# Output projections inside the attention's end, the residual as a transpose, block waits reordered, and routing by batch with the affine folded into the router

**Trace summary.** The page is one execution under the profiler, slowest core; times in us unless marked ns, Lnnn a source line. Parts: engine busy times, 40 slices in busy tenths (PEclk is TensorE's granted clock), DMA queues, the critical chain, the costliest instruction groups (busy, mean ns, idle before and its releaser), DMA issues.

```text
span 1176.4 us, 27194 instructions
## 1 busy us (share of the span) xinstructions
PE 1064.2 (90%) x10235; PEld 855.2 (73%) x10360; DVE 702.1 (60%) x1371; ACT 766.8 (65%) x1433; POOL 625.3 (53%) x470
## 2 busy tenths in 40 slices
PE   2988999999999999989999899998529999999995
PEld 2546777777776777767777557656529999999995
DVE  6735656665665666646663206437567787878872
ACT  3446888888887888868884233252217778787872
POOL 3836777789999777857781000000024545454533
PEclk9998999999999999989999999998658999999998
DMA  8498777799789887887770000010365777878752
GB/s 261 138 401 314 254 258 262 262 331 333 277 264 297 306 312 256 276 289 258 256 252 2 1 0 1 1 36 1 119 206 183 233 236 223 248 214 252 206 141 27
DMA packets 107238, 240.72 MB, mean 205 GB/s; under 512 B 14848, under 2 KB 55808, under 8 KB 107136
## 3 DMA queue, kind: packets, MB, share of 16 engines
q1 hardware_dynamic: 96032, 222.57, 55.3%
q0 software_dynamic: 11104, 16.71, 6.9%
HBM read 218.20 MB, written 18.94 MB: 202 GB/s over the span
## 4 chain that ended last, share of the span: by engine, by line
PE 73%; POOL 10%; DVE 6%; issue 4%; DMA 4%; ACT 2%; SPq 0%; DVEq 0%; POOLq 0%; ACTq 0%
PE ps L1007 22%; PE ps L781 16%; PE ps L724 8%; PE ps L713 6%; POOL arena_b L537 6%; PE ps L879 5%; PE ps L886 3%; PE ps L706 3%; POOL arena_b L544 3%; PE ps L687 2%; PE ps L855 1%; POOL MN L488 1%; DMA k_parts<-arena_b 1%; PE ps L838 1%; DVE tail L1465 1%
## 5 line engine op out<-in xcount | busy, mean ns | idle before, releaser
L1423 DVE CUSTOM_DVE_ANT_0 arena_b<-ps,arena_b 128x1024 f32<-128x1024 f32 x256 | 304.1, 1223 | 212.4 <-PE ps L713 192.0
L1158 ACT ACTIVATE arena_pt<-ps 128x512 f32<-128x512 f32 x512 | 282.9, 599 | 71.4 <-PE ps L781 71.2
L537 POOL TENSOR_TENSOR arena_b<-arena_b,MN 128x1024 f32<-128x1024 f32 x128 | 274.1, 2141 | 13.5 <-DMA arena_b<-in_fside 11.9
L781 PE MATMUL ps<-consts,arena_b 128*128 128x128 f32 x2048 | 269.1, 279 | 0.6 <-POOL arena_b L544 0.6
L781 PEld LDWEIGHTS ps<-consts,arena_b 128*128 128x128 f32 x2048 | 226.2, 142 | 32.3 <-issue 26.8
L544 POOL TENSOR_SCALAR arena_b<-arena_b,rowmax 128x1024 f32<-128x1024 f32 x128 | 143.5, 1121 | 109.8 <-DVE rowmax L1423 109.3
L1144 ACT ACTIVATE arena_b<-arena_b,rowmax 128x512 f32<-128x512 f32 x256 | 186.3, 728 | 16.2 <-DVE rowmax L1423 16.2
L609 POOL DMA_INDIRECT out_rows<-ysb,ctxT x46 | 90.0, 1957 | 124.2 <-DVE ysb L1712 114.2
L724 PE MATMUL ps<-arena_pt,V 128*32 128x128 f32 x4096 | 139.0, 277 | 0.7 <-DVE ctxq L1410 0.7
L724 PEld LDWEIGHTS ps<-arena_pt,V 128*32 128x32 f32 x4096 | 104.7, 110 | 46.8 <-issue 46.4
L594 POOL DMA_DIRECT2D out_rows<-arena_qk x1 | 0.8, 794 | 222.0 <-ACT arena_pt L1227 222.0
(11 more groups left out here) (235 smaller groups left out, 1755.2 us busy)
## 6 DMA issues: line engine op xcount, KB each, us to landing
arena_b<-in_fside SPq DMA_DIRECT2D x256, 512.0 KB, 4.6
arena_b<-in_e_w SPq DMA_DIRECT2D x46, 1024.0 KB, 5.7
q_parts<-arena_b SPq DMA_DIRECT2D x8, 512.0 KB, 6.9
k_parts<-arena_b SPq DMA_DIRECT2D x8, 512.0 KB, 9.0
QF<-q_parts SPq DMA_DIRECT2D x8, 512.0 KB, 6.8
QF<-k_parts SPq DMA_DIRECT2D x8, 512.0 KB, 10.6
QF<-q_parts SPq DMA_DIRECT2D x16, 256.0 KB, 5.3
QF<-k_parts SPq DMA_DIRECT2D x16, 256.0 KB, 5.1
```

Of the source, the lines that this page charges most:

```text
L537: tt(SC[:, j, :], SC[:, j, :], m.rearrange("p a k -> p (a k)"), ALU.add).then_inc(masked, 1)
L781: last = pe.transpose(ps[:, 4 + g % TBANKS, t * P:(t + 1) * P], SC[:, j, half * BLK + t * P:half * BLK + (t + 1) * P], ident)
L1158: go(PT[:, e, r, half * BLK:(half + 1) * BLK], ps[:, 4 + (16 * i + 2 * j + half) % TBANKS, :], ACT.Exp, scale=-1.0).then_inc(exp_done, 1)
L1423: v.tensor_tensor_reduce(out=SC[:, j, :], in0=ps[:, 2 * (j % 2):2 * (j % 2) + 2, :].rearrange("p a k -> p (a k)"), in1=SC[:, j, :], scale= ...
```

**Timings so far.**

| what | value |
|---|---|
| median of 3 executions | 1177.95 us (1176.52 to 1182.12) |
| the profiled execution | 1178.27 us, its span 1176.4 us |
| busy share of the span | TensorE 90%, ScalarE 65%, VectorE 60%, GpSimd 53% |
| 640 to 800 us of the span | TensorE 151.0 us busy of 160, granted clock 0.91, then 1.00 |
| 820 to 860 us of the span | TensorE 20.1 us busy of 40, VectorE 27.0, granted clock 0.59 |

**Computes.**

```python
x = x + (ctx @ Wo + bo)                       # ctx: 16 heads, masked and biased softmax
h = _ln(x) * g2 + beta2
x = x + _gelu2(h @ W1 + b1) @ W2 + b2         # 256 -> 1024 -> 256
...
hidden = gelu(x @ down_W.T + down_b)          # 256 -> 64
hidden = hidden @ expert_W[id].T + expert_b[id] + domain_emb[id]
x = _ln(hidden @ up_W.T + up_b + x) * ln_gamma + ln_beta
...
h = _ln(x) * ln_g + ln_b
h = (h - h.mean(tokens)) * rsqrt(h.var(tokens) + 1e-8)
h = h * gamma + beta                          # per batch and feature
probs = softmax(h @ router_w)                 # 8 experts
gates, idx = top_k(probs, 2); gates = gates / gates.sum(-1)
y = sum over the 2 experts of gate * (relu(h @ w1[e] + b1[e]) @ w2[e] + b2[e])
return x + y
```

**Modification.**

- The first two output projections run inside `end()` of the attention, in pieces between its last steps; the residual is a transpose of `XT` that opens each accumulation, where it was a matmul with the identity that closed it.
- ScalarE evicts the first block's norm ahead of the second block's root. A block's contraction waits for seven of the eight activations, and for the eighth ahead of its last step; the adapter's steps and the next projection stand earlier in it. The last block's `ffn_sum` and `down_in` stand ahead of the third block's last norm.
- Batch 0 is scored and chosen by itself. For batch 1 the router's weights take scale and shift (`w_rs`, `w_rv`); ScalarE writes the scaled rows to `HA`. The gate weights `w8` are formed behind the choice of experts.
- The split of the first expert's weights stands ahead of the list, two others ahead of the first rows; the first expert's first matmuls wait for the high part of the rows alone.

```diff
+        HA = [arena_pt[:, 4096 * c + 1024:4096 * c + 2048] for c in range(DC)]
+        w_rs, w_rv = (small[:, 80 + 16 * n:96 + 16 * n].rearrange("p (c n) -> p c n", c=DC) for n in range(2))
...
+            def project(g, tiles=range(4)):
+
+                b, k = divmod(g, 2)
+                if g >= 2:
+                    pe.wait_ge(EV["x3"], g - 1)
+                for t in tiles:
+                    tok = slice(b * S + k * BLK + t * P, b * S + k * BLK + (t + 1) * P)
+                    for c in range(DC):
+                        mm(by_row(k, 0, t, c), XT[:, c, tok], ident, start=True, stop=False, is_transpose=True)
+                        for kc in range(DC):
+                            last = mm(by_row(k, 0, t, c), ctxT[:, kc, tok], w_o[:, kc, c * P:(c + 1) * P], start=False,
+                                      stop=kc == DC - 1)
+                if t == 3:
+                    last.then_inc(EV["wo"], 1)
+
             def end():
+
                 i = SEC * QT
                 pe.wait_ge(octcp_done, i)
                 to_rows(2 * i - 1)
+                pe.wait_ge(ld_w4, 16 * 7)
+                pe.wait_ge(ttr_done, HPC * i)
+                project(0, range(0, 2))
                 pe.wait_ge(exp_done, 16 * i)
                 pe.wait_ge(norm_done, 2 * i)
                 for piece in range(4):
                     pv(SEC - 1, 1, piece)
+                project(0, range(2, 4))
                 to_rows(2 * i)
+                project(1, range(0, 1))
                 to_cols(2 * i)
+                project(1, range(1, 4))
                 pe.wait_ge(octcp_done, i + 1)
...
-            def project(g):
-
-                b, k = divmod(g, 2)
-                if g >= 2:
-                    pe.wait_ge(EV["x3"], g - 1)
-                for t in range(4):
-                    tok = slice(b * S + k * BLK + t * P, b * S + k * BLK + (t + 1) * P)
-                    for c in range(DC):
-                        for kc in range(DC):
-                            mm(by_row(k, 0, t, c), ctxT[:, kc, tok], w_o[:, kc, c * P:(c + 1) * P], start=kc == 0,
-                               stop=False)
-                        last = mm(by_row(k, 0, t, c), XT[:, c, tok], ident, start=False, stop=True)
-                last.then_inc(EV["wo"], 1)
...
-            project(0)
-            project(1)
             first_norm(0)
...
-                pe.wait_ge(EV["g1"], FC * g + FC)
+                pe.wait_ge(EV["g1"], FC * g + FC - 1)
                 if g >= 2:
-                    pe.wait_ge(EV["nh"], g - 1)
-                contract(g, 0, range(FC))
+                    pe.wait_ge(EV["nh"], DC * (g - 1))
+                contract(g, 0, range(4))
                 if g:
                     expert(g - 1)
-                contract(g, 1, range(3))
+                contract(g, 0, range(4, FC - 1))
+                pe.wait_ge(EV["g1"], FC * g + FC)
+                contract(g, 0, range(FC - 1, FC))
                 if g:
                     up(g - 1)
-                contract(g, 1, range(3, FC))
+                contract(g, 1, range(5))
                 if g and g < 2 * B - 1:
                     project(g + 1)
+                contract(g, 1, range(5, FC))
                 contract(g, 2, range(FC))
                 contract(g, 3, range(2))
...
             def logits(b):
 
-                pe.wait_ge(haff, DC * (b + 1))
-                pe.wait_ge(EV["x3"], 2 * B - 1)
-                for t in range(QT * b, QT * (b + 1)):
+                if b == 0:
+                    pe.wait_ge(haff, DC)
+                    pe.wait_ge(EV["x3"], 2 * B - 1)
+                else:
+                    pe.wait_ge(wr_done, 1)
+                    pe.wait_ge(smx, 1)
+                for t in range(QT):
                     for c in range(DC):
-                        last = mm(ps[:, 0, t * NE:(t + 1) * NE], HT[:, c, t * P:(t + 1) * P], w_r[:, c, :],
-                                  start=c == 0, stop=c == DC - 1)
+                        last = mm(ps[:, 0, (QT * b + t) * NE:(QT * b + t + 1) * NE], HT[:, c, (QT * b + t) * P:(QT * b + t + 1) * P],
+                                  w_r[:, c, :] if b == 0 else w_rs[:, c, :], start=c == 0, stop=c == DC - 1)
+                if b:
+                    pe.wait_ge(wv_done, 1)
+                    for c in range(DC):
+                        last = mm(ps[:, 0, NT * NE:(NT + 1) * NE], ones, w_rv[:, c, :], start=c == 0, stop=c == DC - 1)
                 last.then_inc(lg_mm, 1)
 
+            def counts(b):
+                pe.wait_ge(oh_done, b + 1)
+                flat = oh[:, 2, QT * b:QT * b + QT, :].rearrange("p t e -> p (t e)")
+                n = QT * NE
+                mm(ps[:, 1, n * b:n * b + n], cst(C_TRI), flat, start=True, stop=True)
+                mm(ps[:, 1, P + n * b:P + n * b + n], ones, flat, start=True, stop=True).then_inc(cnt_mm, 1)
+
             def rows(gs):
-                pe.wait_ge(EV["x3"], 2 * B)
                 for g in gs:
+                    b = g // 4
+                    pe.wait_ge(haff1 if b else haff, DC)
 
                     if g >= 2:
                         pe.wait_ge(row_ev, g - 1)
                     for t in range(2):
                         for c in range(DC):
+                            src = HA[c] if b else HT[:, c, 0:S]
+                            i = 2 * g + t - QT * b
                             last = pe.transpose(ps[:, 4 + g % 2, t * D + c * P:t * D + (c + 1) * P],
-                                                HT[:, c, (2 * g + t) * P:(2 * g + t + 1) * P], ident)
+                                                src[:, i * P:(i + 1) * P], ident)
                     last.then_inc(row_mm, 1)
 
+            down_in(3)
             last_norm(2)
-            down_in(3)
             down(3)
             expert(3)
             up(3)
             logits(0)
+            pe.wait_ge(EV["x3"], 2 * B)
             rows(range(0, 2))
             last_norm(3)
             rows(range(2, 4))
             logits(1)
-            rows(range(4, 8))
-
-            pe.wait_ge(oh_done, 1)
-            flat = oh[:, 2, :, :].rearrange("p t e -> p (t e)")
-            mm(ps[:, 1, 0:P], cst(C_TRI), flat, start=True, stop=True)
-            mm(ps[:, 1, P:2 * P], ones, flat, start=True, stop=True).then_inc(cnt_mm, 1)
+            rows(range(4, 6))
+            counts(0)
+            rows(range(6, 8))
+            counts(1)
...
-                pe.wait_ge(hst_ev, n + 1)
+                first = isinstance(n, int) and n == 0
+                pe.wait_ge(*((hst_hi, 1) if first else (hst_ev, n + 1)))
                 pe.wait_ge(lo1, n + 3)
...
+            def time_affine():
+
+                act.wait_ge(wv_done, 1)
+                for c in range(DC):
+                    go(HA[c], HT[:, c, S:2 * S], ACT.Identity, bias=small[:, 9 + 2 * c:10 + 2 * c],
+                       scale=small[:, 17 + 2 * c:18 + 2 * c]).then_inc(haff1, 1)
+
+            def exponentials(b):
+                act.wait_ge(smx, b + 1)
+                go(lg[:, QT * b:QT * b + QT, :], pos[:, QT * b:QT * b + QT, :], ACT.Exp).then_inc(sme, 1)
...
             root(1, 0)
+            first_norm(0)
             root(1, 1)
-            first_norm(0)
...
+            down_in(3)
             last_norm(2)
-            down_in(3)
...
-            act.wait_ge(smx, 1)
-            go(lg, pos, ACT.Exp).then_inc(sme, 1)
-            copy_rows(range(4, 8))
+            exponentials(0)
+            time_affine()
+            copy_rows(range(4, 6))
+            exponentials(1)
+            copy_rows(range(6, 8))
...
-                v.wait_ge(EV["nh"], g + 1)
                 for c in range(DC):
+                    v.wait_ge(EV["nh"], DC * g + c + 1)
                     last = v.bn_stats(stat[:, c, g, :], HT[:, c, g * BLK:(g + 1) * BLK])
...
+            def by_feature(dst, x):
+
+                return tt(dst, w_r, x.rearrange("p (c o) -> p c o", o=1).to_broadcast((P, DC, NE)), ALU.mult)
+
             def time_norm(b):
                 v.wait_ge(tsd, b + 1)
                 link(v.reciprocal(sd[:, :, b], sd[:, :, b]))
                 link(tt(sd[:, :, b], sd[:, :, b], sty[:, 0:2, b], ALU.mult))
+                if b:
+                    by_feature(w_rs, sd[:, :, b]).then_inc(wr_done, 1)
                 link(tt(vt[:, :, b], mvt[:, :, b, 0], sd[:, :, b], ALU.mult))
                 link(tt(vt[:, :, b], sty[:, 2:4, b], vt[:, :, b], ALU.subtract))
+                if b:
+                    by_feature(w_rv, vt[:, :, b]).then_inc(wv_done, 1)
+                    return
...
                 statistics(3, g - 1, out_of(g - 1))
+                if g == 2 * B - 1:
+                    ffn_sum(g)
                 normed(3, g - 1, x_of(g - 1), out_of(g - 1))
                 if g < 2 * B - 1:
                     plus_b2(g + 1)
...
+            def scores(b):
+
+                t = slice(QT * b, QT * b + QT)
+                v.wait_ge(lg_mm, b + 1)
```

(97 more changed lines are left out.)

**Outcome.** Faster: a run takes 1.2% less time than it did.

The changed kernel takes 1163.89 us (median of 4, 1163.67 to 1165.49) against 1177.69 us for the kernel before (median of 4, 1176.52 to 1182.12): a ratio of 0.9879, 95% interval 0.9852 to 0.9906. The profiled executions span 1161.9 and 1176.4 us. The kernel before took 1177.69, 1179.81 and 1178.31 us in the three sessions of this study, so kernels of different sessions are compared by their ratio to it.

A forecast was written before the change was run, and what follows sets the result against it. The prediction took a single chain through TensorE, VectorE and ScalarE to bound the kernel between attention and experts, with no transfer mattering. Savings less costs summed to 14.5 us, giving 1163.5 us, range 1158 to 1169.

The forecast's parts named there:

- The junction: Attention's end: first expansion starts about 5 us earlier, less 0.5 us for the sigmoid table: 4.3 us saved.
- one contraction wait of 0.7: First block: its contraction no longer waits 0.70 us for the last activation, one of four such waits, 2.8 us together.
- a later table load: Attention's end: the sigmoid table now loads later, taking 0.5 us off the earlier start of the first expansion.
- the three later contraction waits: Later blocks: each contraction waits 0.70 us for the last activation; all four blocks together save 2.8 us.
- 16 residuals: Two later projections: residuals as transposes (0.11 us) in place of matmuls (about 0.23 us) save 1.8 us.
- two waits at the norm: Blocks: starting the two later projections earlier hides two waits for the norm, saving 1.2 us.
- The last block: Last block enters the adapter ahead of the third block's last norm, saving 1.4 us.
- shorter statistics: Routing: statistics taken by feature chunk save 0.7 us.
- the folded affine: Routing: batch 1's affine, 1.55 us, leaves the chain, with some 0.3 us of links.
- Logits to counts: Routing: choosing for half the tokens takes 6.2 us, not 7.7, saving 1.5; two matmuls with ones add about 0.9.
- From the counts to the first expert's matmul: Experts' start: gate weights behind the choice cost 0.7 us, split before the list 0.3; first expert starts 0.8 earlier.
- The way to slower that was named: Experts' start: VectorE stands 20 us at a weight split until late weights land, ending at 1183.5 us; slower, chance 0.03.

The follow-up runs named there:

- the middle of the kernel alone changed: Kernel before with projections inside attention's end, residual as transpose, blocks' new waits and steps, ScalarE's order; routing and experts' start as before: 1166.34 us, ratio 0.9874.

**Why the prediction was right, and where its terms were not.**

The prediction was 1163.5 us and the measured time 1163.89. The sum of 14.5 us agrees with the 14.2 us between the traces (13.8 between the medians), but this is in part luck: two steps failed, in opposite directions. Stretches of different traces are counted here from a common point at the attention's end, near 629 us.

The main cause of the gain is the junction between the attention and the first block: the first contraction starts 8.0 us earlier, of 14.2 us in all, because ScalarE no longer holds the first block's norm behind the second block's root, and because the projections fill waits inside the attention's end. With nothing changed but ScalarE's order there (first block's norm evicted ahead of the second block's root) the kernel took 1175.45 us against 1179.81, and the first contraction came 4.0 us earlier. With all of the change but the projections inside the attention's end, it took 1169.90 us against 1179.81, and the first contraction came 2.3 us later than with them. The remaining 1.7 us hold the contraction's wait for the last activation, 0.7, and the shorter residuals; no run here parts these.

- The junction was under-sized: 4.3 us for an earlier start, and one contraction wait of 0.7. The mechanism was right, but the first expansion started 5.66 us earlier, and the prediction left out the clock. The 0.5 us that it took off for a later table load did not show: the load ran beside the expansion, at 645.73 us, and the expansion took 14.00 us with TensorE busy throughout. In the kernel before, TensorE stood idle for 3.94 us ahead of the first expansion, its granted clock was then 0.50 for 652 to 654 us, and from the expansion's start to the contraction it took 16.37 us. With 1.54 us of idle time the clock stayed at 1.00 in both the changed kernel and the one with ScalarE's order alone; in the latter that way took 14.78 us, wait included, so 1.6 us of the gain are the clock's.
- The blocks: 2.1 us for the three later contraction waits, 1.8 for 16 residuals (its figures of 0.23 and 0.11 us give 1.9; a residual with its projections took 0.56 us in place of 0.67, so 1.8), 1.2 for two waits at the norm, 5.1 together. From contraction to contraction the three later blocks gained 1.0, 1.8 and 1.8 us, 4.6 together. A wait that the prediction did not have is inside: the expert's matmul, moved ahead of half of the first tile's steps, waits 1.05 us per block for a table load and an activation. It costs nothing, though. With the adapter's two later steps put back at their old place it was gone, TensorE waited as long for VectorE's norm, and a block took 41.59 us in place of 41.41.
- The last block was predicted with the wrong sign: 1.4 us gained by entering the adapter ahead of the third block's last norm. From the start of the fourth contraction to the last block's adapter sum it took 31.52 us in place of 30.19, so 1.3 us were lost. The step that failed is that the earlier entry shortens the path. With the old order put back the same way took 30.77 us, so 0.75 us are the new order's. In the new order VectorE's sum still waits for the contraction's end, the down projection starts only 0.4 us earlier, and behind it ScalarE evicts the norm until 796.7 us and then loads an activation table, 1.28 us that ran under the down projection in the old order. The other 0.6 us lie in no step that was put back; the last up projection took 3.58 us there against 2.73 in the kernel before, with a granted clock of 0.74 and of 1.00 in the 2 us in which it started.
- Routing: shorter statistics, the folded affine and links were put at 2.55 us and gave 2.36. Logits to counts was put at 0.6 us net (two matmuls with ones at 0.9 against half the choosing, 1.5) and gave 0.82.
- From the counts to the first expert's matmul: the prediction had a loss of 1.0 us ahead of the gather and a gain of 0.8 behind it. It was 2.6 us lost (21.19 to 23.81) and 2.7 gained (11.02 to 8.32), so the sum held and both terms were too small. The split of the first expert's weights ends 2 us behind the list, because the weights wait to be requested behind the gate weights' store (at 846.13 us, 3.0 us behind the choice of each slot's expert at 843.14; before it was 1.6 us, and no run put the store back); but its absence beside the first gather gives those 2 us back. With the split put behind the list again the gather's first piece took 3.12 us in place of 1.07, and the whole way 32.21 us in place of 32.13. In three other kernels with the split ahead of the list the way took 32.57 to 33.36 us, so its new place is no gain.
- The way to slower that was named, VectorE standing at a weight split until late weights land, did occur, at 1.9 us and not at 20, and was paid back by the gather.

So the total was met because an under-sized junction (3.0 us) made up for the last block (2.7 us: 1.4 predicted as a gain, 1.3 lost), for blocks that gained 0.5 us less, and for 0.5 us lost behind the first expert's start. That last stretch varied by 1.0 us over the eight traces, so the 0.5 us need no cause.

**What to carry to other kernels.**

Where one phase hands over to the next, read each engine's order of waits before its amount of work: one small instruction of the second block, which waits for VectorE, cost 4 us here by standing ahead of the first block's eviction, 1.6 of them at TensorE's lower clock. A wait taken from one engine can be found again at another, as the 1.05 us at the expert's matmul here, so compare the period of the loop (41.41 against 41.59 us) and not the wait. An instruction moved off the path of one engine can slow another that then runs beside it, as the split did the gather, so count both sides of the move.

**What the runs showed of the hardware.**

A GpSimd indirect gather's first piece took 1.07 us while VectorE stood idle, and 3.12 us when VectorE had begun, 0.1 us before it, a 2.29 us subtraction of two tiles of 128x2048 in SBUF. It took 3.12 us in the kernel before, with ScalarE's order alone changed, with the middle of the kernel alone changed, and with the split put back behind the list. In the changed kernel the gather's later pieces show it too: two that began during a subtraction took 2.32 and 1.90 us, while the one that was running when a subtraction began took 0.97, and that subtraction its usual 2.29. The Trainium skill, "SBUF — State Buffer", section "Who interferes with whom", states that a VectorE instruction with two inputs in SBUF contends with a GpSimd instruction that reads SBUF, and that the order of issue decides which of the two blocks. The trace agrees as far as a piece that comes second is held: the first grows by 2.05 us, nearly the 2.18 us that were left of the subtraction. No run here shows that a VectorE instruction which comes second is held, or that a shared port is the cause.

Behind 3.94 us without a matmul the granted clock fell to 0.50 (1.2 GHz), and the expansion that followed took 15.61 us; behind 1.54 us it stayed at 1.00 (2.4 GHz), and the same 32 records took 14.02. In the last block, where TensorE works in short pieces between waits (1.10 and 1.07 us busy of 2.00 from 796 to 800 us in the changed kernel), it fell too, at a different place in each kernel: from 800 us on in the changed one (0.56, then 0.50), where the up projection took 3.79 us against 2.73 before.
